# Attention sums inverted in the core stage, closing stage divided on VectorE and normalised on ScalarE

## What was changed

The core stage no longer stores the sums. Four transfers spread the four sum rows of `o_sb` over 128 partitions by 16, ahead of the stores of the features; VectorE inverts the 128x16 tile at unit 10 (for the half copied at unit 2) and at unit 28 (for the half copied at unit 18), each time after a wait for those transfers; SyncE then stores the result. The closing stage loads the inverted sums in four transfers; TensorE spreads them, and VectorE multiplies straight from PSUM. ScalarE applies the norm as scale and bias; VectorE computes that bias (`offset`).

```diff
@@ attn_core
+    INVERT_AT = (5, 14)
...
                 for h in range(4):
+                    sp.dma_start(total[qc][32 * h:32 * h + 32], o_sb[qc][32 * h + EA:32 * h + EA + 1]
+                                 .rearrange("j (r f) -> j r f", f=EA)).then_inc(gathered[qc], 16)
+                for h in range(4):
                     sp.dma_start(feats[EA * h:EA * (h + 1)], o_sb[qc][32 * h:32 * h + EA]).then_inc(stored[qc], 16)
-                    sp.dma_start(sums_out.rearrange("b h n -> (b h) n")[bass.ds(t * 4 + h, 1), qc * CH:(qc + 1) * CH],
-                                 o_sb[qc][32 * h + EA:32 * h + EA + 1]).then_inc(stored[qc], 16)
+
+            def store_recip(t, k, qc):
+                sp.wait_ge(recip_done, t * 2 + qc + 1)
+                sp.sem_inc(passed, 1)
+                sp.dma_start(recips_out.rearrange("b g q r f -> (b g) q r f")[bass.ds(t, 1), qc]
+                             .rearrange("x r f -> (x r) f"), recip[qc][:]).then_inc(recip_out[qc], 16)
...
                     load2(t + 1, k + p, 1 - p)
                 if not (static and t == 0):
                     store(t - 1, k, 1)
+                    store_recip(t - 1, k, 1)
+                store(t, k, 0)
                 if not (static and t + 1 >= NI):
                     shift_rows(t + 1, k + p, 1 - p)
-                store(t, k, 0)
+                store_recip(t, k, 0)
...
+            def invert(t, qc):
+                ve.wait_ge(gathered[qc], t * 64 + 64)
+                if not (isinstance(t, int) and t == 0):
+                    ve.wait_ge(recip_out[qc], t * 16)
+                ve.reciprocal(recip[qc][:], total[qc][:]).then_inc(recip_done, 1)
...
+                    if n == 2 * INVERT_AT[0] and not first:
+                        invert(t - 1, 1)
+                    if n == 2 * INVERT_AT[1]:
+                        invert(t, 0)
@@ attn_close
-                sp.wait_ge(recip_done, t + 1)
                 sp.wait_ge(hT_done, t * DC + DC)
+                sp.wait_ge(share_mm, t * DC + DC)
                 sp.sem_inc(passed, 1)
-                sp.dma_start(total[p][:], sums[k, :, p * CH:(p + 1) * CH]).then_inc(h_in[p], 16)
+                for g in range(QUADS):
+                    sp.dma_start(recip[p][4 * g:4 * g + 4], recips[k, g, p].rearrange("(h r) f -> h (r f)", h=4)
+                                 ).then_inc(h_in[p], 16)
...
             def share_out(t, k, p):
-                pe.wait_ge(recip_done, t + 3)
+                pe.wait_ge(h_in[p], k * 80 + 80)
                 for c in range(DC):
-                    pe.wait_ge(share_done, t * DC + c + 1)
+                    pe.wait_ge(hT_done, t * DC + c + 1)
...
-            def copy_share(t, k, p):
-                for c in range(DC):
-                    act.wait_ge(share_mm, t * DC + c + 1)
-                    act.wait_ge(hT_done, t * DC + DC)
-                    act.copy(share[p][:, c], share_ps[p][c][:]).then_inc(share_done, 1)
-            pipelined(act, NC, [(copy_share, 0)])
+            def norm(t, k, p):
+                act.wait_ge(offset_done, t + 1)
+                act.wait_ge(stored[p], k * 16 + 16)
+                for a in range(TPC):
+                    act.activation(out[p][:, a], res[p][:, a], ACT.Identity, bias=offset[p][:, a:a + 1],
+                                   scale=rstd[p][:, a:a + 1]).then_inc(normed, 1)
+            pipelined(act, NC, [(norm, 2)])
...
-            pipelined(pool, NC, [(divide, 0), (add_bias, 0), (root, 1)])
+            pipelined(pool, NC, [(add_bias, 0), (root, 1)])
...
-            def invert(t, k, p):
-                ...
-                ve.reciprocal(recip[p][:], total[p][:]).then_inc(recip_done, 1)
+            def divide(t, k, p):
+                ve.wait_ge(h_in[p], k * 80 + 80)
+                ve.wait_ge(y_mm, t * 2 + 2)
+                for c in range(DC):
+                    ve.wait_ge(share_mm, t * DC + c + 1 + 2 * DC)
+                    ve.tensor_tensor(hT[p][:, c], h[p][:, c], share_ps[p][c][:], ALU.mult).then_inc(hT_done, 1)
...
-            def norm(t, k, p):
+            def offsets(t, k, p):
                 ve.wait_ge(rstd_done, t + 1)
-                ve.wait_ge(stored[p], k * 16 + 16)
-                for a in range(TPC):
-                    ve.tensor_scalar(out[p][:, a], res[p][:, a], mv[p][:, a, 0:1], rstd[p][:, a:a + 1],
-                                     ALU.subtract, ALU.mult).then_inc(normed, 1)
-            pipelined(ve, NC, [(invert, 0), (add, 1), (moments, 1), (norm, 2)])
+                ve.scalar_tensor_tensor(offset[p][:], mv[p][:, :, 0], -1.0, rstd[p][:], ALU.mult, ALU.mult
+                                        ).then_inc(offset_done, 1)
+            pipelined(ve, NC, [(divide, 0), (add, 1), (moments, 1), (offsets, 2)])
```

More of the change, by code:

```diff
@@ L233, in _, with attn_core @@
             pipelined(dve_, NC, [(rest_parts, 0), (value, 0)])
-def attn_core(nc, parts, values, ident, heads_out, sums_out):
+def attn_core(nc, parts, values, ident, heads_out, recips_out):
     UNITS = 4 * KT
@@ L288, in attn_core @@
         o_sb = [st.sb(f"o_sb{i}", [P, CH]) for i in range(2)]
+        total = [st.sb(f"total{i}", [P, EA]) for i in range(2)]
+        recip = [st.sb(f"recip{i}", [P, EA]) for i in range(2)]
         row_ps = [st.ps(f"row_ps{i}", [P, 2, CH]) for i in range(2)]
@@ L308, in attn_core @@
         stored = [st.sem(f"stored{i}") for i in range(2)]
+        gathered = [st.sem(f"gathered{i}") for i in range(2)]
+        recip_done = st.sem("recip_done")
+        recip_out = [st.sem(f"recip_out{i}") for i in range(2)]
         passed = st.sem("passed")
@@ L369, in _ @@
             store(NI - 1, 0, 1)
+            store_recip(NI - 1, 0, 1)
             for qc in range(2):
-                sp.wait_ge(stored[qc], 128 * NI + 128)
+                sp.wait_ge(stored[qc], 64 * NI + 64)
+                sp.wait_ge(recip_out[qc], 16 * NI)
         @blk.tensor
@@ L477, in _ @@
                 pool.memset(k2[p][ROWS:K2], 1.0).then_inc(ones_set, 1)
-                pool.sem_inc(stored[p], 128)
+                pool.sem_inc(stored[p], 64)
         @blk.vector
@@ L512, in copy_o @@
                 ve.wait_ge(v_mm, t * TURNS + (qc + 1) * KT + V_CREDIT)
-                ve.wait_ge(stored[qc], t * 128 + 128)
+                ve.wait_ge(stored[qc], t * 64 + 64)
+                if not (isinstance(t, int) and t == 0):
+                    ve.wait_ge(gathered[qc], t * 64)
                 ve.tensor_copy(o_sb[qc][:], o_ps[:]).then_inc(o_read, 1)
+            def invert(t, qc):
+                ve.wait_ge(gathered[qc], t * 64 + 64)
+                if not (isinstance(t, int) and t == 0):
+                    ve.wait_ge(recip_out[qc], t * 16)
+                ve.reciprocal(recip[qc][:], total[qc][:]).then_inc(recip_done, 1)
             def body(t, k, p):
@@ L538, in _, with attn_close @@
             copy_o(NI - 1, 1)
+            invert(NI - 1, 1)
 EPS = 1e-5
-def attn_close(nc, x, heads, sums, proj_wT, proj_b_row, ident, x1):
+def attn_close(nc, x, heads, recips, proj_wT, proj_b_row, ident, x1):
     with Stage(nc, "cl") as st:
@@ L553, in attn_close @@
         h = [st.sb(f"h{i}", [P, DC, CH]) for i in range(2)]
-        total = [st.sb(f"total{i}", [HA, CH]) for i in range(2)]
         recip = [st.sb(f"recip{i}", [HA, CH]) for i in range(2)]
-        share = [st.sb(f"share{i}", [P, DC, CH]) for i in range(2)]
         xr = [st.sb(f"xr{i}", [P, TPC, D]) for i in range(2)]
@@ L565, in attn_close @@
         rstd = [st.sb(f"rstd{i}", [P, TPC]) for i in range(2)]
+        offset = [st.sb(f"offset{i}", [P, TPC]) for i in range(2)]
         share_ps = [[st.ps(f"share_ps{i}{c}", [P, CH]) for c in range(DC)] for i in range(2)]
@@ L573, in attn_close @@
         spread_done = st.sem("spread_done")
-        recip_done = st.sem("recip_done")
         share_mm = st.sem("share_mm")
-        share_done = st.sem("share_done")
         hT_done = st.sem("hT_done")
@@ L582, in attn_close @@
         rstd_done = st.sem("rstd_done")
+        offset_done = st.sem("offset_done")
         normed = st.sem("normed")
@@ L622, in _ @@
             pe.sem_inc(y_mm, 4)
+            pe.sem_inc(share_mm, 2 * DC)
             pe.wait_ge(const_in, 48)
@@ L646, in _ @@
         def _(act):
-            act.sem_inc(share_done, 2 * DC)
-            def copy_share(t, k, p):
-                for c in range(DC):
-                    act.wait_ge(share_mm, t * DC + c + 1)
-                    act.wait_ge(hT_done, t * DC + DC)
-                    act.copy(share[p][:, c], share_ps[p][c][:]).then_inc(share_done, 1)
-            pipelined(act, NC, [(copy_share, 0)])
+            act.sem_inc(normed, 2 * TPC)
+            def norm(t, k, p):
[5 more added lines that the diff above has]
+            pipelined(act, NC, [(norm, 2)])
         @blk.gpsimd
@@ L659, in _ @@
             pool.sem_inc(xb_done, 2)
-            pool.sem_inc(hT_done, 2 * DC)
             for p in range(2):
@@ L666, in _ @@
             pool.wait_ge(const_in, 48)
```

(16 more changed lines are left out.)

## The program it belongs to

```python
def _L0_attn_ref(x, qkv_w, qkv_b, proj_w, proj_b):
    qkv = jnp.einsum('bsd,ed->bse', x, qkv_w) + qkv_b
    ...                                   # q, k, v: (8, 16 heads, 1024, 16)
    scores = jnp.einsum('bhqe,bhke->bhqk', q, k) * scale
    attn = jax.nn.softmax(scores, axis=-1)
    out = jnp.einsum('bhqk,bhke->bhqe', attn, v)
    ...
    out = jnp.einsum('bsd,ed->bse', out, proj_w) + proj_b
    return out

x = _layernorm(x + _L0_attn_ref(x, ...), axis=-1)   # (x - mean) / sqrt(var + 1e-05)
x = ...                                             # local attention and gated FFN, TTT layer, last projection
```

## The kernel as it stood

| what | value |
|---|---|
| time, median of 3 runs (lowest to highest) | 6516.86 us (6516.32 to 6517.52) |
| the profiled execution's own time, and its span | 6523.31 us, 6521.5 us |
| granted TensorE clock, mean | 0.949 |
| PE, DVE, ACT, POOL busy | 5833.2, 4089.2, 2995.0, 1822.1 us |
| core stage, first to last copy of `co_o_ps` | 324.4 to 1818.7 us, PE about 90% busy |
| closing stage, first load of sums to last norm | 1826.0 to 2098.2 us |
| granted clock and PE busy, 1900 to 1950 us | 0.59, 27.58 of 50 us |
| one chunk of the closing stage, start of an inversion to the next | 1938.80 to 1955.87 us |

### Profiler output for the unedited kernel

One profiled execution on the slowest core, in us unless ns is written; L12 is line 12 of the kernel. 1 busy time (PEld: TensorE's weight loads), 2 busy tenths in 40 slices (PEclk: granted clock), 3 DMA queues, 4 the chain that ended last, 5 costly groups with the idle time before them and its releaser, 6 DMA issues. The chain is left out here.

```text
span 6521.5 us, 122596 instructions
## 1 busy us (share of the span) xinstructions
PE 5833.2 (89%) x33868; PEld 3321.9 (51%) x33868; DVE 4089.2 (63%) x9905; ACT 2995.0 (46%) x6773; POOL 1822.1 (28%) x1778
## 2 busy tenths in 40 slices
PE   8799999999954999998999799999899898888677
PEld 4222222222222566666555466666455465666566
DVE  6788888888634666665222466666333233888787
ACT  2177777777710566665111366666211122222266
POOL 2100000000023566665111366666221100222155
PEclk9799999999966999999999899999899998999888
DMA  7656555565423000001111101001212155323332
GB/s 226 144 80 89 76 88 82 81 89 74 65 81 104 26 30 29 29 29 52 52 48 35 43 29 31 29 29 31 84 55 63 43 184 186 83 83 83 89 97 81
DMA packets 517552, 477.87 MB, mean 73 GB/s; under 512 B 65308, under 2 KB 435792, under 8 KB 515408
## 3 DMA queue, kind: packets, MB, share of 16 engines
q1 hardware_dynamic: 517456, 476.74, 31.1%
HBM read 315.74 MB, written 160.01 MB: 73 GB/s over the span
## 5 line engine op out<-in xcount | busy, mean ns | idle before, releaser
L491 DVE TENSOR_REDUCE co_neg_max<-co_row_ps 128x1 f32<-128x1024 f32 x1024 | 1217.0, 1220 | 265.9 <-PE co_row_ps L387 262.7
L460 ACT ACTIVATE co_probs<-co_col_ps 128x512 f32<-128x512 f32 x2048 | 1117.6, 597 | 420.4 <-PE co_col_ps L404 394.0
L404 PE MATMUL co_col_ps<-co_q,co_k 99*128 99x512 bf16 x2048 | 706.7, 382 | 9.4 <-ACT co_probs L460 6.6
L387 PE MATMUL co_row_ps<-co_k,co_q 96*128 96x512 bf16 x2048 | 632.7, 391 | 33.5 <-DMA co_k<-qk_parts 26.7
L1067 POOL TENSOR_TENSOR wa_probs<-wa_probs,wa_recip 128x512 f32<-128x512 f32 x512 | 522.2, 1041 | 465.9 <-DVE wa_recip L1108 465.9
L1096 DVE CUSTOM_DVE_ANT_0 wa_sim<-wa_s_ps,wa_mask 128x256 f32<-128x256 f32 x1024 | 376.7, 415 | 403.0 <-PE wa_s_ps L927 383.1
L988 ACT ACTIVATE wa_probs<-wa_sim,wa_low 128x256 f32<-128x256 f32 x1024 | 510.9, 501 | 193.3 <-DVE wa_low L1096 193.3
L413 PE MATMUL co_o_ps<-co_probs,co_v 128*32 128x512 f32 x4096 | 545.7, 605 | 57.6 <-DVE co_o_sb L514 54.2
L404 PEld LDWEIGHTS co_col_ps<-co_q,co_k 99*128 99x128 bf16 x2048 | 195.3, 96 | 656.5 <-ACT co_probs L460 431.3
L1341 ACT ACTIVATE gf_ge<-gf_g_ps,gf_bias 128x512 f32<-128x512 f32 x192 | 131.8, 687 | 824.3 <-PE gf_g_ps L1315 824.3
L896 PE MATMUL wa_qk_ps<-wa_w,wa_hT 128*128 128x512 f32 x1024 | 483.5, 616 | 1.0 <-ACT wa_hT L977 1.0
(11 more groups left out here) (216 smaller groups left out, 10086.8 us busy)
## 6 DMA issues: line engine op xcount, KB each, us to landing
co_q<-qk_parts SPq DMA_DIRECT2D x384, 128.0 KB, 8.7
co_k<-qk_parts SPq DMA_DIRECT2D x384, 128.0 KB, 11.3
qk_parts<-pj_split SPq DMA_DIRECT2D x96, 256.0 KB, 2.8
rec<-tp_recs SPq DMA_DIRECT2D x16, 1028.0 KB, 7.0
ts_rc<-rec SPq DMA_DIRECT2D x64, 257.0 KB, 2.7
values<-pj_v SPq DMA_DIRECT2D x64, 256.0 KB, 3.6
co_v<-values SPq DMA_DIRECT2D x32, 512.0 KB, 13.6
wa_xr<-x SPq DMA_DIRECT2D x128, 128.0 KB, 2.0
```

The costliest lines, as they stand in the source:

```text
L387: mm = pe.matmul(row_ps[u % 2][:, half], q1[p][0:ROWS, h, qt * P:(qt + 1) * P], k1[p][0:ROWS, h, half * CH:(half + 1) * CH], start=True, s ...
L404: pe.matmul(col_ps[pos % 3][:], k2[p][0:K2, h, kt * P:(kt + 1) * P], q2[p][0:K2, h, qc * CH:(qc + 1) * CH], start=True, stop=True).then_in ...
L460: act.activation(probs[m % 4][:, h], col_ps[place(m, h) % 3][:], ACT.Exp, scale=float(EA) ** -0.5).then_inc(col_read, 1)
L491: ve.tensor_reduce(neg_max[p][:, u:u + 1], row_ps[u % 2][:].rearrange("r a n -> r (a n)"), AXX, ALU.max, negate=True).then_inc(maxed, 1)
```

## Expected

The prediction took TensorE, about 90% busy, with row banks waiting for VectorE in the core stage, and no single engine in the closing stage. 6517 - 118 + 170 = 6569 us, shaded to 6565, range 6435 to 6625 us.

## Measured

Run time went up by 2.8%.

The changed kernel takes 6699.35 us (median of four runs, 6686.71 to 6706.42), the kernel before 6517.19 us. The ratio is 1.0277, with a 95% interval from 1.0259 to 1.0294: slower by 2.8%. The forecast was slower, by 0.7%, and the time lies above the stated range.

The account below looks back on a forecast made before the run.

Parts of the forecast that it names:

- The queue is first in, first out: Core stage, SyncE's queue: the inversion's four transfers, issued right behind V's load, land behind it; V took 13.3 us.
- VectorE stands there for 6.7 us: Core stage, unit 10: waits of 5.2 plus about 1.5 us, 0.8 hidden; 5.9 us in about 29 bodies, 170 us lost.
- the clock behind the stall: Core stage, TensorE after each wait at unit 10: the prediction named no clock cost there and gave it no term.
- the sum: Whole kernel: 6517 - 118 + 170 = 6569 us, shaded to 6565 us.
- The inversions and the new stores cost little in the core stage: Core stage: inversions, small and in VectorE's gaps, and the stores cost little; no size given.
- The closing stage saves 118 us: Closing stage: a chunk falls from 17.07 us to TensorE's 9.7 us at the low clock; 16 x 7.4 = 118 us saved.
- the right two terms: Closing stage 118 us saved, core stage's wait at unit 10 170 us lost.
- The named way to the other side: Core stage: small transfers pass queued loads or land before unit 10; about 6400 us; chance of faster by over 0.2% 0.26.

## Review

### Why the prediction gave the right sign and too small a loss

The main cause of the slowdown is a wait: in 29 of the 32 bodies of the core stage VectorE stands at unit 10 until four transfers of 2 KB have landed, which SyncE issued when about 2 MB of loads were still ahead of them. TensorE stops with it (190.8 us in all), and its clock falls to half, which cost about 73 us more; together that is the core stage's growth of 264.4 us. With the inversion six units later, and all else as changed, the kernel takes 6433.57 us instead of 6699.35. With the transfers issued ahead of the loads and the inversion left where it was, it takes 6427.99 us.

- **The queue is first in, first out, so the gathers land with V: right.** In the traced body they landed 11.2 us after issue, V 13.6 us after its own just ahead of them; issued ahead of the column operands' and V's loads, behind the row operands' alone, they took 4.9 us. The Trainium skill, "DMA: Bandwidth & Descriptors", section "Queues, rings and completion order", says that each DMA engine takes a queue's descriptors in ring order and that a semaphore's increment lands only after every earlier write of that engine. By that rule small size buys no early landing behind large loads; the trace agrees.
- **VectorE stands there for 6.7 us, the second row bank hides 0.8 us, 29 bodies, in all 170 us: the right mechanism, a size somewhat too small.** VectorE stood 6.75 us in the traced body and 7.2 us at the mean of 29 bodies. The matmuls' own wait for the banks measured 190.8 us in 30 stalls, 29 of them of 3.6 to 8.1 us, 6.6 us at the mean against 5.9 predicted. So the second bank hid about 0.6 us. The count of bodies was right. Unit 10 was read from one body of the kernel before, where V took 13.3 us to land; the median of all went from 13.6 to 14.6 us with the change, and the row operands' loads, now behind the second inversion, were issued about 1 us later in the body.
- **The step that failed: the clock behind the stall, which the sum put at nothing.** The prediction priced a stall at its length alone and left TensorE at full speed after it. The trace shows a granted clock of 1.00 (2.4 GHz) up to the middle of the stall, then 0.50 (1.2 GHz), also for the first matmuls after it: eight products in 1.94 us instead of 1.06. In the core stage the clock fell 29 times, and 146.3 us of matmuls ran at 0.50; half of that, 73.2 us, is an estimate of the loss. 190.8 + 73.2 = 264.0 us is the growth of the core stage, measured as 264.4. With the inversion one turn later the matmuls stood for 104.6 us and the clock's part stayed at 71.1 us, again the whole loss (176.3 us). With the inversion two turns later the clock fell only five times, and 27.4 us of stalls and 8.5 us of the clock were 35.9 of a loss of 38.2 us. The Trainium skill, "TensorE: Matmul & The Clock Gate", "Part 1: The HAM clock gate", gives an idle array half the clock; the trace agrees.
- **The inversions and the new stores cost little in the core stage: right.** With the wait moved away the stage took 1494.1 us, as before (1494.3).
- **The closing stage saves 118 us, as TensorE's 9.7 us at the low clock remain of a chunk's 17.07: too much; it saved 96.3 us.** The changed closing stage alone, on the old core stage, made the kernel 93 us faster. The 17.07 us were right: from the first residual add of the first chunk to that of the fifteenth (1846.43 to 2086.47 us) the kernel before took 17.15 us for a chunk. After, five pairs of chunks take from 2131.11 to 2241.92 us, 11.08 us for a chunk and not 9.7. The second chunk of a pair runs at full clock (1.98 + 3.72 us), which the prediction did not have; but ahead of the first TensorE waits about 7.1 us for its load of `h`, and the prediction had no such wait. 6.07 us saved in each of 16 chunks are 97 us. SyncE issues that load only behind the store of an earlier chunk, which waits for ScalarE's norm; that this order sets the pair's length is read from the trace, and no run tested it.
- **The sum.** The rows carried the right two terms with the right signs. With the measured sizes of both, 96 saved against 191 lost, the kernel would have taken about 6612 us, inside the range; the missing 73 us of the clock put the time above it. Another 9 us were lost outside the two stages, and no run explains them. The named way to the other side, that the transfers land before unit 10, was a real one: moving them ahead of the loads did give 6428 us.

### What to carry to other kernels

A small transfer whose result an engine waits for lands with whatever was issued ahead of it on its queue: place the wait by that landing time, or issue the transfer ahead of the loads, since the 1.7 us that it takes in an empty queue tells nothing. An operation of 0.25 us on an engine off the critical path can stop the critical engine for nearly all of its wait (here 6.1 of 6.75 us) when it stands in the middle of an ordered program between two buffers. When a change makes TensorE stand again and again, count besides the wait what the clock costs after it; here that was about 2.5 us for each stall behind which the clock fell.

### What the runs showed of the hardware that was not expected

The cost of the clock did not follow the length of the stall. Stalls in which the matmuls stood for 6.6 and for 3.6 us at the mean (29 each) both brought the granted clock to 0.50 and cost the same 2.5 us each. Short stalls could do it too, but not always. With the first inversion at unit 12, eight of the 29 stalls lasted only 1.7 to 2.8 us, and the clock fell behind each of them. With it at unit 14, the clock fell behind five stalls of 1.5 to 2.3 us, while it stayed at 1.00 behind another of 1.86 us. The waits of about 0.9 us for the copy of `o_ps`, some 60 in every kernel, never brought it down: in the kernel before, it stayed at 1.00 through the core stage. In the traced body the clock was back at 1.00 some 4 us after TensorE had begun again (0.50 up to 1516 us, 0.83 in the mean of the next 4 us, 1.00 from 1520 us).
